# Later keys zeroed after the exponent, experts' first layer in fp32 row halves, and another division of a threshold search

### What does this kernel compute?

```python
# L0 attention: keep the larger half of the scores of each query
scores = einsum('bqd,bkd->bqk', q, k) / sqrt(64)
thr = top_k(scores, 1056 // 2)[0][..., -1:]
attn = softmax(scores * (scores >= thr)); out = attn @ v @ W_out + b_out

# L0 ffn: causal attention, 4 heads x 4 experts, head dimension 16
scores = einsum('bnesd,bntd->bnest', q, k) * d ** 0.5 + causal   # -inf above the diagonal
att = softmax(scores); qkv = einsum('bnest,bntd->bnesd', att, v)

# L1 ffn: 16 experts 64 -> 128 -> 64, the two largest gates are kept
h = relu(x @ w1[e] + b1[e]); y[e] = h @ w2[e] + b2[e]; out = sum of gate[e] * y[e]
```

### Which lines change?

In the search, GpSimd makes `base` before it waits for the counts instead of after them; tile 4 passes from VectorE to ScalarE at round 9 instead of 12; VectorE keeps the next sequence's scores from round 16 on instead of 15. In the causal attention's second pass, the matmuls that add -1e30 on the diagonal blocks are left out, and GpSimd zeroes the exponents of later keys in the ring's buffer; a mix of such a unit waits for it, and the split of the maxima stands between these zeroings. In the experts, weights and inputs stay fp32; the even experts use rows 0 to 63 of weights and inputs (which are held twice), the odd ones rows 64 to 127.

```diff
-HANDED_AT = 12
+HANDED_AT = 9
...
-                            elif HEAD_AT + 3 <= r < HEAD_AT + 3 + NT:
-                                keep_scores(dve, chain, to, r - HEAD_AT - 3)
+                            elif HEAD_AT + 4 <= r < HEAD_AT + 4 + NT:
+                                keep_scores(dve, chain, to, r - HEAD_AT - 4)
...
+                            pool.tensor_scalar(base[:, a], rng[:, of, a], 0.5 ** (r + 2), None, ALU.mult).then_inc(s_pchain, 1)
                             pool.wait_ge(s_ca[g], ...)
...
-                            pool.tensor_scalar(base[:, a], rng[:, of, a], 0.5 ** (r + 2), None, ALU.mult).then_inc(s_pchain, 1)
                             pool.wait_ge(s_up[g], n + 3)
...
+        edges = [i for i, (_, parts_) in enumerate(seconds) if parts_[0][3] == 128 * parts_[0][1]]
+        SPLIT_AFTER = 4
...
                             last = pe.matmul(ps2[0:m, u % 2, col:col + wide], ky[:, n, 128 * j:128 * j + m],
-                                             q[:, n, e, s0:s0 + wide], start=True, stop=not edge)
-                            if edge:
-                                d = min(128, wide)
-                                last = pe.matmul(ps2[0:m, u % 2, col:col + d], eyeb[:, 0:m], hide_t[:, 0:d], start=False, stop=True)
+                                             q[:, n, e, s0:s0 + wide], start=True, stop=True)
...
                         pe.wait_ge(s_e, u + 1)
+                        if i in edges:
+                            pe.wait_ge(s_cut, len(edges) * n + edges.index(i) + 1)
...
-                    for n in range(passes):
-                        split_maxima(pool, chain, n)
+                    def zero_later(n, i):
+                        u = N2 * n + i
+                        parts_ = seconds[i][1]
+                        k_, (_, j, _, _, wide) = len(parts_), parts_[0]
+                        m, d = height(j), min(128, wide)
+                        p = pt[0:m, u % NP, 0:k_ * wide].rearrange("p (a s) -> p a s", a=k_)[:, :, 0:d]
+                        pool.wait_ge(s_e, u + 1)
+                        pool.affine_select(p, p, [[0, k_], [1, d]], ALU.is_ge, 0.0, base=0, channel_multiplier=-1).then_inc(s_cut, 1)
+
+                    for n in range(NH):
+                        for i in edges:
+                            zero_later(n, i)
+                            if 1 <= n <= passes and i == SPLIT_AFTER - 1:
+                                split_maxima(pool, chain, n - 1)
+                            if n == NH - 1 and passes == NH and i == max(x for x in edges if x <= LAST_BY + 1):
+                                split_maxima(pool, chain, n)
...
-        xt = k.sb("xt", [2 * C, 2, 3, 3, CHUNK], BF16)
-        rest = k.sb("rest", [2 * C, CHUNK])
+        xt = k.sb("xt", [2 * C, 2, 3, CHUNK])
...
-                split_weights(dve, chain, w1f[:], w1m[:], w1[:])
-                split_weights(dve, chain, wgf[:], wgm[:], wg[:])
...
-                split_moving(dve, chain, ps_a[:, c % 2, 0:CHUNK], xt[:, to, c], rest[:], s_xt)
+                dve.tensor_copy(xt[:, to, c], ps_a[:, c % 2, 0:CHUNK]).then_inc(s_xt, 1)
...
-                for a, (mine, theirs) in enumerate(PASSES):
-                    last = pe.matmul(ps_a[0:n, 1, col:col + EXPERTS], xt[:, to, t // 3, mine, 128 * (t % 3):128 * (t % 3) + n], wg[:, theirs],
-                                     start=a == 0, stop=a == 2)
+                last = pe.matmul(ps_a[0:n, 1, col:col + EXPERTS], xt[0:C, to, t // 3, 128 * (t % 3):128 * (t % 3) + n], wg[0:C], start=True, stop=True)
...
-            for a, (mine, theirs) in enumerate(PASSES):
-                last = pe.matmul(ps_h[:, e % 2, 0:CHUNK], w1[:, theirs, FF * e:FF * (e + 1)], xt[:, at, u % 3, mine], start=a == 0, stop=a == 2)
-            last.then_inc(s_h, 1)
+            rows = slice(C * (e % 2), C * (e % 2) + C)
+            pe.matmul(ps_h[:, e % 2, 0:CHUNK], w1[rows, FF * e:FF * (e + 1)], xt[rows, at, u % 3], start=True, stop=True).then_inc(s_h, 1)
```

More of the change, by code:

```diff
@@ L1632, in ffn_attend @@
         s_e = k.sem("exponents")
+        s_cut = k.sem("later_keys_zeroed")
         s_pv = k.sem("values_mixed")
@@ L1878, in second @@
                             m = height(j)
-                            edge = s0 == 128 * j
                             last = pe.matmul(ps2[0:m, u % 2, col:col + wide], ky[:, n, 128 * j:128 * j + m],
-                                             q[:, n, e, s0:s0 + wide], start=True, stop=not edge)
-                            if edge:
-                                d = min(128, wide)
-                                last = pe.matmul(ps2[0:m, u % 2, col:col + d], eyeb[:, 0:m], hide_t[:, 0:d], start=False, stop=True)
+                                             q[:, n, e, s0:s0 + wide], start=True, stop=True)
                         last.then_inc(s_p2, 1)
@@ L2936, in l1_experts @@
         k = Space(nc, ctx, "f")
-        w1f = k.sb("w1f", [2 * C, EXPERTS * FF])
-        w1m = k.sb("w1m", [2 * C, EXPERTS * FF], BF16)
-        w1 = k.sb("w1", [2 * C, 2, EXPERTS * FF], BF16)
+        w1 = k.sb("w1", [2 * C, EXPERTS * FF])
         b1 = k.sb("b1", [FF, EXPERTS])
         w2 = k.sb("w2", [FF, EXPERTS, C])
-        wgf = k.sb("wgf", [2 * C, EXPERTS])
-        wgm = k.sb("wgm", [2 * C, EXPERTS], BF16)
-        wg = k.sb("wg", [2 * C, 2, EXPERTS], BF16)
+        wg = k.sb("wg", [2 * C, EXPERTS])
         bg = k.sb("bg", [128, EXPERTS])
@@ L3026, in _ @@
             def _(sp):
-                for dst, name in ((w1f, "f_w1"), (b1, "f_b1"), (w2, "f_w2"), (wgf, "f_wg"), (b2, "f_b2p"), (eye, "eye"), (both, "f_both"), (iota, "f_iota")):
+                for dst, name in ((w1, "f_w1"), (b1, "f_b1"), (w2, "f_w2"), (wg, "f_wg"), (b2, "f_b2p"), (eye, "eye"), (both, "f_both"), (iota, "f_iota")):
                     sp.dma_start(dst[:], w[name]).then_inc(s_w, 16)
```

### What did one profiled run look like?

The page is one execution under the profiler, slowest core; times in us unless marked ns, Lnnn a source line. Parts: engine busy times, 40 slices in busy tenths (PEclk is TensorE's granted clock), DMA queues, the critical chain, the costliest instruction groups (busy, mean ns, idle before and its releaser), DMA issues. The chain is left out here.

```text
span 12483.8 us, 168627 instructions
## 1 busy us (share of the span) xinstructions
PE 8379.2 (67%) x55994; PEld 5067.6 (41%) x55994; DVE 8858.6 (71%) x16942; ACT 6520.9 (52%) x11464; POOL 4515.6 (36%) x7575
## 2 busy tenths in 40 slices
PE   4656554444544445366999999975557889886887
PEld 4545442333433333233444444435453444443333
DVE  5767644988998989745666666646666888886665
ACT  0101012888888888711555555551116888885444
POOL 6777721656666556442000000001111222222333
PEclk8878765555555555555999999995558999998888
DMA  3333310000000000033221121211101111112433
GB/s 89 97 96 96 97 29 6 2 4 3 3 3 3 4 3 3 12 89 66 38 38 37 36 38 38 38 32 34 34 25 42 45 44 42 47 42 50 79 74 75
DMA packets 510831, 509.71 MB, mean 41 GB/s; under 512 B 340081, under 2 KB 402199, under 8 KB 507623
## 3 DMA queue, kind: packets, MB, share of 16 engines
q1 hardware_dynamic: 460743, 365.85, 13.3%
q0 software_dynamic: 49312, 134.45, 3.7%
HBM read 347.07 MB, written 83.80 MB: 35 GB/s over the span
## 5 line engine op out<-in xcount | busy, mean ns | idle before, releaser
L1259 ACT ACTIVATE cs_junk_a<-cs_s,cs_cand 128x1056 bf16<-128x1056 f32 (+1 forms) x1888 | 2190.9, 1161 | 304.6 <-POOL cs_cand L1243 227.4
L1965 ACT ACTIVATE ds_pt<-ds_ps 128x512 f32<-128x512 f32 (+2 forms) x2624 | 1418.9, 567 | 1080.9 <-PE ds_ps L1884 698.9
L1754 DVE TENSOR_REDUCE ds_mx<-ds_ps 128x2 f32<-128x1024 f32 (+3 forms) x1536 | 1423.0, 955 | 653.8 <-PE ds_ps L1723 478.4
L2782 DVE TENSOR_SCALAR_CACHE_REDUCE es_sc<-es_ps_s,es_tmin 128x1024 f32<-128x1024 f32 (+1 forms) x1152 | 1415.3, 1276 | 102.7 <-PE es_ps_s L2878 102.0
L2749 ACT ACTIVATE es_ex<-es_sc,es_nmax 128x1056 bf16<-128x1056 f32 (+1 forms) x1152 | 1344.1, 1170 | 194.2 <-DVE es_sc L2782 188.5
L362 POOL DMA_INDIRECT as_g<-in_fmap,as_idx x1024 | 1203.9, 1176 | 435.6 <-issue 308.7
L2878 PE MATMUL es_ps_s<-es_qt,es_kt 64*128 64x512 f32 (+1 forms) x4608 | 1227.2, 632 | 47.1 <-DVE es_sc L2782 32.0
L1880 PE MATMUL ds_ps<-ds_q,ds_ky 99*128 99x512 bf16 (+4 forms) x5376 | 1024.8, 269 | 150.0 <-issue 100.6
L1158 DVE SCALAR_TENSOR_TENSOR cs_junk_p<-cs_s,cs_cand,cs_marks 128x1056 f32<-128x1056 f32 x832 | 1061.1, 1312 | 0.0
L1076 PE MATMUL cs_ps_s<-cs_eye,cs_s 128*128 128x128 f32 (+1 forms) x1296 | 290.1, 404 | 951.6 <-ACT cs_s L1067 951.6
L1720 PE MATMUL ds_ps<-ds_ky,ds_q 96*128 96x512 bf16 (+3 forms) x3072 | 846.8, 338 | 91.3 <-DVE ds_mx L1754 40.0
(11 more groups left out here) (500 smaller groups left out, 18204.0 us busy)
## 6 DMA issues: line engine op xcount, KB each, us to landing
fs_gb_all<-gates_t SPq DMA_DIRECT2D x96, 704.0 KB, 10.5
ds_q<-qk SPq DMA_DIRECT2D x384, 132.0 KB, 3.5
es_qt<-es_qt SPq DMA_DIRECT2D x128, 264.0 KB
es_kt<-es_kt SPq DMA_DIRECT2D x128, 264.0 KB
attended<-ds_ot SPq DMA_DIRECT2D x256, 70.1 KB
hs_ot<-attended SPq DMA_DIRECT2D x64, 280.5 KB
as_gq<-in_a_qfeat SPq DMA_DIRECT2D x16, 1024.0 KB
as_g<-in_fmap,as_idx POOLq DMA_INDIRECT x1024, 2.8
```

The source lines that it names most:

```text
L1259: act.activation(junk_a[0:n, t - LONE], s[0:n, of, t], ACT.Sign, bias=cand[0:n, of, t:t + 1], scale=-1.0, accum_out=cnt[0:n, of, t:t + 1]) ...
L1754: dve.reduce_max(mx[:, t, c, 2 * pair:2 * pair + 2], ps1[:, u % 2, :, 0:wide], axis=AX).then_inc(s_p1k, 1)
L1965: act.activation(pt[0:m, u % NP, 0:wide], ps2[0:m, u % 2, 0:wide], ACT.Exp).then_inc(s_e, 1)
L2782: dve.tensor_scalar(sc[0:n, hh, t, 0:LAST], ps_s[0:n, u % NP].rearrange("p a n -> p (a n)"), -0.125, tmin[0:n, hh, t:t + 1], ALU.mult, ALU ...
```

### How fast was the old version?

| | before |
|---|---|
| time, median of 3 (lowest, highest) | 12492.77 us (12488.69, 12497.65) |
| the profiled execution's own time | 12485.84 us |
| its span | 12483.8 us |
| PE, DVE busy | 8379.2 us (67%), 8858.6 us (71%) |
| ACT, POOL busy | 6520.9 us (52%), 4515.6 us (36%) |
| 2808 to 3120 us (sparse search): DVE, ACT, PE, POOL busy of 312 us | 277.47, 264.23, 147.98, 193.06 |
| 6552 to 6864 us (causal attention): PE, DVE, ACT, POOL busy of 312 us | 283.27, 208.40, 176.05, 23.71 |
| 11856 to 12168 us (experts): PE, DVE, ACT, POOL busy of 312 us | 251.87, 193.40, 132.57, 113.26 |
| one count of the lone tile on VectorE (L1162) | 1.31 us |

### What did the forecast say?

Three successive stages, so gains add: ScalarE ends each search block, TensorE bounds the attention's second pass. Search 110 us, attention 95, experts 54 and 40 sum to 299 us: 12,194 us, range 12,090 to 12,330.

### Did it help?

Run time stayed within half a per cent, down by 0.31%.

The changed kernel took 12456.51 us (median of 7 runs, 12447.18 to 12462.7) beside 12493.24 us before: ratio 0.9969, 95% interval 0.9958 to 0.9981. It is faster by 37 us (0.3%), where 299 us were forecast. The profiled execution has a span of 12460.9 us.

The account below looks back on a forecast made before the run.

Parts of the forecast that it names:

- The attention: Causal attention's second pass, about 2,490 us, bound by TensorE: leaving out mask matmuls and zeroing on GpSimd gains 95 us.
- The gain: Attention's second pass: 2,304 mask matmuls of 0.06 us issue time each go, 131 us at most.
- The price: Attention, GpSimd: zeroing has about a microsecond of slack; the later split delays the maxima's turning half a microsecond in 48 heads.
- The search: Sparse search, 16 blocks: ScalarE ends the block and waits about 13 us per search; 7 us per search gained, 110 us.
- GpSimd's making of the base: Sparse search: making it ahead of the wait takes about 0.4 us out of each round's turn.
- The experts: Expert stage with fp32 row halves: 54 us from pairs and 40 us from splits that go.
- faster pairs of experts: Experts: two fp32 products in separate row halves replace six bf16 passes; 0.14 us for 384 pairs, 54 us.
- the splits of inputs and weights that go: Experts: inputs and weights no longer need splitting, a gain of 40 us.
- ScalarE's second eviction: Experts: it holds back the second half in turn, so only 0.14 us per pair was counted.
- an overlapping pair: Experts: two fp32 row-half products take 0.62 us, scaled from eight records of 512 columns in 1.99 us.

### Why was the prediction wrong?

The prediction was 12,194 us and the kernel took 12,456.5 us: faster, as forecast, but by 37 us and not by 299 us. The direction came from search and experts; the size failed in the attention, and in the search.

**The attention, the step that failed most.** The prediction said that leaving out the mask matmuls is worth 131 us at most and 95 us after a small charge for GpSimd, as the zeroing has about a microsecond of slack and the split of the maxima only delays their turning by half a microsecond in 48 heads. Measured, the attention became 92.5 us longer. With only this part of the change undone the kernel took 12370.96 us, 86 us less than with it. This is the main cause of the small gain: the price of hiding by GpSimd, 169 us in the attention, against the 80 us that leaving out the masks is worth there. Two terms of the sum were wrong:

- The gain. A mask does take 0.06 us of issue, but with masks and zeroing both left out the attention's stage took 2425.4 us against 2504.9 us with the masks: 80 us, not 131. The prediction called the stage bound by TensorE. Part of the issue time that was taken out came back as waiting for ScalarE and VectorE: in 2250 us of the stage the profile's largest waits of TensorE for these two add up to 119 us with neither masks nor zeroings, and to 87 us before. TensorE's busy share of over 0.9 did not show this, as its records overlap.
- The price. The zeroings and the split of the maxima (16 small operations that divide the first pass's row maxima into bf16 parts) are done by one engine, GpSimd, in the order of its program, and the split takes 3.65 us in one piece. With neither masks nor zeroings the attention took 2425.4 us, with the change 2594.1 us: 169 us for hiding by GpSimd. The zeroings alone are cheap: 0.4 us in a head that has 23 of them and no split. In the last head of each block a mix waits 2.5 us for a zeroing that stands behind the split, and in the others the turning of the maxima waits up to 1 us for a split that stands behind four zeroings. The prediction looked at the slack of a zeroing and at the delay of the split, each by itself, and not at a zeroing behind the split.

After the wait of 2.5 us in every block, and after those in the third head in nearly every one, TensorE ran at 1.2 instead of 2.4 GHz for 3 to 10 us: 376 us of the stage instead of 149. It isn't the lack of mask work that brings the clock down: with neither masks nor zeroings it was 157 us at half clock, with both 339 us. But the clock is not the whole price. With the split cut into steps, one or two behind each zeroing, the time at half clock fell by 174 us and the stage by only 25 us. The steps then stood between the zeroings that a mix of four experts needs: the first mix of the second and of the third head took 2.62 us instead of 1.00 us, that of the last head 1.80 us, and the last turning waited 1.8 us. These make 5.9 of the 9.3 us that a block of four heads took longer than with neither masks nor zeroings, without any half clock. How the 169 us of the change itself divide between waits and clock stays open. At half speed 376 - 157 = 219 us can have cost at most 110 us. That the loss goes back to the split's place was shown for the last head, where moving the split forward brought 55 us; that the rest does is argued from the exponents of the change and of the kernel without masks and zeroings laid side by side, which part at the splits.

**The search: the right engine, the gain three times too large.** The prediction took 7 us per search, 110 us, because ScalarE ends the block and waits 13 us per search for candidates. ScalarE does end it, and still does, now 5.7 us behind VectorE. But only 34.7 us came. Per search, from 2330 to 4850 us, the waits for candidates fell from 172.2 / 13 = 13.2 to 92.2 / 13 = 7.1 us, so 6 us; three more counts of 1.16 us took 3.5 us back, and 1.1 us more were waited for the keys. That leaves 1.5 us, and 2.2 us were measured (34.7 us in 16 searches). The term that failed is how much of the wait goes: the prediction took GpSimd's making of the base, at 0.4 us, out of every round, and the operation itself takes 0.23 us. With only the base put back behind the wait the kernel took 12488.91 us, so of the 35 us about 30 are the early base's and few the new division's. The prediction priced GpSimd's small operations as if they ran alone; beside VectorE's counts of two tiles they take up to 1.15 us, so that in many rounds ScalarE's next counts start when VectorE's have ended, whatever stands before them. In the first nine of the 26 rounds the early base changes nothing (0.03 us or less each), and in the last six 0.1 us in all.

**The experts: about the right sum, by luck.** The prediction said 94 us: 54 us by faster pairs of experts and 40 us by the splits of inputs and weights that go. Measured were 87 us. The pairs gained nothing: where nothing else runs they took 1.98 and 1.56 us in turn, 1.77 us on average, against 1.75 us. The row halves do overlap (four records in 0.89 us when both can start, against six in 1.07 us before), but in every other pair the second expert's product waits for ScalarE's second eviction, and the four take 1.30 us. That was foreseen, at 1.6 us on average; it came out at 1.77. The prediction had 0.62 us for an overlapping pair, scaled from eight records of 512 columns in 1.99 us; that scales to 0.68 us, and neither is the 0.89 us measured. In the traces all of the gain is where the chunks' inputs are made: from one pair of batches to the next, 126.4 us became 115.7 us, and laid side by side by ScalarE's evictions the 10 us arise around the two turnings of the inputs, about 5 us in some eight pairs each. There one copy of 0.51 us stands for VectorE's chain of five operations (on average 516, 524, 548, 442 and 756 ns). Some of it can be clock: TensorE's time at half clock in the stage fell from 227 to 189 us. No run took the experts apart, so this division is read from the two traces only. Ahead of the stage, the split of the weights gave 16.6 us. By this reading the splits that go were worth more than twice the 40 us, and the faster pairs nothing of the 54.

### What carries over to other kernels?

Before a small piece of work is given to an idle engine, look at what else that engine does and in which order: its idle share tells nothing about how long a request stands behind the longest chain of its own, and cutting that chain into steps only spreads the wait if the steps stand between requests that one consumer needs together. Price a matmul that goes by what the stage does without it, and not by its issue time, as long as other engines are waited for in the same loop. And take the length of a small GpSimd operation from the rows beside the VectorE instruction that will run with it.

### What did the runs show that was not expected?

- GpSimd's zeroing of 128 columns took 0.29 us, of 256 columns 0.41 us and of 512 columns 0.64 us.
- A wait of 2.5 us of TensorE, at a clock of 0.96 in the 10 us before, was followed by a clock of 0.53 in the next 10 us. Two waits of about a microsecond within 2 us were followed by 3 to 7 us at half in the third head of a block, and in the second head, but for one block, by none.
- TensorE's waits can hide in its own busy time: of four experts' products that run side by side, one started 1.67 us late, and the profile's waits name 0.24 us of it.
- GpSimd's operation on two columns took 0.20 us alone and 1.15 us beside VectorE's two-input count of 1.31 us.
